# The query projection of an attention stage as one run of twelve products

## The diff under test

In the even half the first six products of the projection move from before the transposes of tile 3 to behind them. In the odd half the last six move from behind the transposes of tile 2 to before the weighing of tile 0. The products, their operands and every wait stay as they are.

```diff
@@ half_even, TensorE
                 turn_probs(i, 0, 2)
                 weigh(i, n, par, 0, 1)
-                if queries:
-                    project_q(*queries, 0, 2)
                 turn_probs(i, 0, 3)
                 if queries:
-                    project_q(*queries, 2, KD)
+                    project_q(*queries, 0, KD)
                 weigh(i, n, par, 0, 2)
```

## What the kernel has to compute

```python
q = jnp.einsum('bsd,ed->bse', x, Wq).reshape(bsz, seqlen, HQ, D)   # 32 heads of 128
k = jnp.einsum('bsd,ed->bse', x, Wk).reshape(bsz, seqlen, HK, D)   # 8 heads
v = jnp.einsum('bsd,ed->bse', x, Wv).reshape(bsz, seqlen, HK, D)
q = _rope(_rmsnorm(q, q_norm_w), pos); k = _rope(_rmsnorm(k, k_norm_w), pos)
k_all = jnp.concatenate([kc, k], axis=1)   # 512 cached keys and 128 new ones
v_all = jnp.concatenate([vc, v], axis=1)
scores = jnp.einsum('bqhd,bkhd->bhqk', q, k_all) * SCALE     # k repeated for 4 query heads
probs = jax.nn.softmax(jnp.where(valid[:, None, None, :], scores, -1e+30), axis=-1)
o = jnp.einsum('bhqk,bkhd->bqhd', probs, v_all).reshape(bsz, seqlen, HQ * D)
return jnp.einsum('bse,de->bsd', o, Wo)
```

## Baseline

| what | value |
|---|---|
| median of 3 runs | 1394.19 us |
| profiled execution: time, span | 1394.78 us, 1392.6 us |
| granted TensorE clock | 0.999 |
| TensorE busy | 1367.8 us, 98% |
| VectorE busy | 962.3 us, 69% |
| ScalarE busy | 861.2 us, 62% |
| GpSimd busy | 636.3 us, 46% |

### Its profile

One profiled execution on the slowest core, in us unless ns is written; L12 is line 12 of the kernel. 1 busy time (PEld: TensorE's weight loads), 2 busy tenths in 40 slices (PEclk: granted clock), 3 DMA queues, 4 the chain that ended last, 5 costly groups with the idle time before them and its releaser, 6 DMA issues. The chain is left out here.

```text
span 1392.6 us, 26967 instructions
## 1 busy us (share of the span) xinstructions
PE 1367.8 (98%) x7344; PEld 1152.4 (83%) x7344; DVE 962.3 (69%) x2053; ACT 861.2 (62%) x2198; POOL 636.3 (46%) x793
## 2 busy tenths in 40 slices
PE   7999999989999999999999999999999999999997
PEld 6888899977888888888888888888888888888885
DVE  5754466677667678776666787776667877666774
ACT  3432244467666667776666687766667777666664
POOL 3010200044555556555555566555556555555552
PEclk9999999999999999999999999999999999999999
DMA  6446225433222224232222334122223342222210
GB/s 222 136 130 185 80 79 180 163 129 103 54 54 54 54 68 130 86 85 55 55 56 56 86 113 116 53 56 56 56 56 115 97 119 54 55 56 56 56 52 16
DMA packets 128624, 121.20 MB, mean 87 GB/s; under 512 B 86849, under 2 KB 108482, under 8 KB 125426
## 3 DMA queue, kind: packets, MB, share of 16 engines
q1 hardware_dynamic: 119338, 81.55, 20.7%
q0 software_dynamic: 7984, 33.73, 7.6%
q10 hardware_dynamic: 1152, 4.19, 0.8%
HBM read 111.01 MB, written 13.50 MB: 89 GB/s over the span
## 5 line engine op out<-in xcount | busy, mean ns | idle before, releaser
L641 POOL TENSOR_SCALAR prob<-prob,rden 128x640 f32<-128x640 f32 x256 | 215.5, 847 | 241.1 <-DVE rden L1914 240.7
L1432 ACT CAST pt_h<-ps 128x512 fp32r<-128x512 f32 x320 | 184.4, 587 | 224.4 <-PE ps L1053 222.2
L1920 DVE TENSOR_TENSOR pt_l<-ps,pt_h 128x512 fp32r<-128x512 f32 x320 | 217.2, 688 | 129.5 <-ACT pt_h L1432 129.4
L1426 ACT ACTIVATE prob<-ps,negmax 128x640 f32<-128x640 f32 x256 | 205.9, 806 | 56.7 <-DVE negmax L1909 55.9
L1909 DVE CUSTOM_DVE_ANT_0 ps<-ps,mask,rs_q 128x640 f32<-128x640 f32 x256 | 225.9, 883 | 16.6 <-PE ps L1037 16.6
L1053 PE MATMUL ps<-ident,prob 128*128 128x128 f32 x1280 | 182.8, 273 | 1.0 <-POOL prob L641 1.0
L1053 PEld LDWEIGHTS ps<-ident,prob 128*128 128x128 f32 x1280 | 154.0, 141 | 27.0 <-POOL prob L641 1.9
L744 PE MATMUL ps<-w_h,x_hl 128*128 128x512 f32 x384 | 159.1, 414 | 0.2 <-DVE w_l L1839 0.2
L746 PE MATMUL ps<-w_h,x_hl 128*128 128x512 f32 x384 | 151.1, 393 | 0.0
L745 PE MATMUL ps<-w_l,x_hl 128*128 128x512 f32 x384 | 150.4, 392 | 0.0
L636 POOL TENSOR_TENSOR part_s<-q_raw,turn 128x512 f32<-128x512 f32 x62 | 80.0, 1290 | 109.8 <-ACT q_raw L1399 109.8
(11 more groups left out here) (273 smaller groups left out, 3217.4 us busy)
## 6 DMA issues: line engine op xcount, KB each, us to landing
kc<-in_k_cache SPq DMA_DIRECT2D x512, 32.0 KB, 1.7
vc<-in_v_cache SPq DMA_DIRECT2D x512, 32.0 KB, 1.8
x_hl<-x_scratch POOLq DMA_DIRECT2D x30, 512.0 KB, 3.8
w_raw<-in_w SPq DMA_DIRECT2D x8, 1024.0 KB, 4.9
turn<-turn_scratch SPq DMA_DIRECT2D x31, 256.0 KB, 2.7
w_raw<-in_wq POOLq DMA_DIRECT2D x6, 1024.0 KB, 6.1
w_raw<-in_wo POOLq DMA_DIRECT2D x6, 1024.0 KB, 5.6
w_gu<-in_w_gu SPq DMA_DIRECT2D x11, 512.0 KB, 3.8
```

Of the source, the lines that this page charges most:

```text
L641: pool.tensor_scalar(prob[s][:, h], prob[s][:, h], rden[:, s, h:h + 1], 1.0, ALU.mult, ALU.mult).then_inc(prob_ready, 1)
L1426: act_e.activation(prob[s][:, h], s_ps[:, h % 2, 0:KEYS], ACT.Exp, bias=negmax[:, s, h:h + 1], scale=-1.0, accum_out=den[:, s, h:h + 1]).t ...
L1432: act_e.copy(pt_h[(s + t) % 2][:], ps[:, PT[t % 2]]).then_inc(pt_high, 1)
L1920: dve.tensor_tensor(pt_l[x][:], ps[:, PT[t % 2]], pt_h[x][:].bitcast(F32), ALU.subtract).then_inc(pt_low, 1)
```

## On the chip

The edit cost 0.72% of the run time.

| kernel | median | ratio to the kernel before, 95% interval |
|---|---|---|
| before | 1393.88 us (4 runs, 1392.58 to 1394.42) | 1 |
| with the change | 1403.9 us (4 runs, 1401.79 to 1404.73) | 1.0072 [1.0059, 1.0085] |

The change costs 10.0 us by the medians. The profiled execution has a span of 1401.2 us against 1392.6 us, so 8.6 us of it can be followed in the traces. These are the lines of the page after; the instructions are the same in number.

The account below looks back on a forecast made before the run. The prediction took TensorE, busy for 98% of the span, to bound the attention. It put some 6 us of waits in plain odd halves and some 4 us in those with weight pieces at about 8 us together: 1402 us, range 1395.5 to 1409.

Parts of the forecast that it names:

- the change saves TensorE nothing: TensorE in the attention: no product and no switch between transposes and 512-column products goes away, so nothing to gain.
- the even half costs nothing and the odd half has the loss: Attention halves: nothing expected in the even half; waits in 31 odd halves make up the loss.
- the tile's transposes slip by 1.39 us: Odd half: six products now precede tile 2's transpose, which moves from 708.65 to 710.04; raw query copy slips to 712.07.
- TensorE waits 0.25 us for the rotated query: Plain odd halves, 25 of them: TensorE waits about 0.25 us where it had 0.7 us in hand, some 6 us.
- the 1.39 us from the eviction of tile 2 to the copy of the raw query: ScalarE, odd half: the copy comes 1.39 us behind the eviction, so it slips from 710.68 to 712.07.
- the six halves with weight pieces lose up to 1 us each: Six odd halves where ScalarE and VectorE also round weight pieces: up to 1 us each, some 4 us more.
- it comes to about 8 us together: Whole kernel: plain odd halves and those with weight pieces together cost about 8 us, giving 1402 us.
- The strongest way to the other side: TensorE waits only in six halves with weight pieces: about 1396 us, no change; chance 0.20 for within 0.2%.

## Review

### Why the prediction was right in its time, and where its terms were off

The main cause of the 10 us: in the odd half six of the twelve projection products moved ahead of the transposes of key tile 2, so this tile was transposed 1.35 us later (3.52 us behind the first projection product, not 2.17). ScalarE and VectorE have fixed lists, and behind the eviction of this tile (ScalarE's copy of it out of PSUM) stand an exponential, the copy of the raw query and, in some steps, pieces of weights. They now came too late for TensorE. With the exponential put behind the copy of the raw query and the weight pieces put ahead of the eviction, and the products left as the change has them, the kernel took 1391.42 us instead of 1403.9.

Point by point:

- That the change saves TensorE nothing, because a transposed tile keeps products on both sides wherever it stands. No run shows a saving above 0.3%, and none settles whether there is a small one. With the run of twelve in the even half alone the ratio was 0.9989 [0.9979, 0.9998]. With the waits taken away by two moves in ScalarE's list it was 0.9985 [0.9974, 0.9995], and with these moves alone 0.9995 [0.9986, 1.0005], which overlaps.
- That the even half costs nothing and the odd half has the loss. Right: with the odd half changed alone the kernel took 1404.87 us, a ratio of 1.0081 [1.0064, 1.0098].
- That the tile's transposes slip by 1.39 us and the raw query's copy by as much, so that TensorE waits 0.25 us for the rotated query in each of 25 plain odd halves, some 6 us in all. The mechanism was right and the size was half: there are 24 such halves (seven of the 31 have pieces, not six), the wait was 0.12 us and the 24 steps lost 2.95 us. Its own times give only 0.18 us (ready at 715.46, wanted at 715.28); the 0.25 us has no working. The term that was mis-sized is the 1.39 us from the eviction of tile 2 to the copy of the raw query. It was taken as work, but after the change the distance was 1.26 us: before it, the copy had by its times waited itself for the projection (the rows are below the list). With the six products at 1.35 us and not 1.39, everything behind the copy came 0.17 to 0.19 us earlier than forecast.
- That the six halves with weight pieces lose up to 1 us each, 4 us in all. Too low: the three steps in which pieces of the output weights (W_O) are rounded lost 1.32 us each and the three with pieces of the key, value and query weights (W_KV, W_Q) 0.64 us, 5.9 us in all. (The seventh such half, in the first step, lost as much as the first three, but that step's even half became shorter by about the same.) What the prediction left out is that VectorE has the remainders of the first pieces ahead of the remainder of tile 2, and that ScalarE rounds these pieces only behind tile 2's eviction. So with two W_O pieces there the third product of tile 2 waited 0.77 us, beside the waits for the query (0.33 us) and for the remainder of tile 4 (0.16 us); with one W_KV piece it waited 0.17 us. With the pieces rounded ahead of the eviction, these steps fell to 0.28 and 0.13 us over the kernel before.
- That it comes to about 8 us together. The two terms as written, 6 and 4 us, add up to 10 and not 8, and no reason is given for the lower total. The same steps lost 8.8 us in the profiled runs: 3 us less than forecast in the plain ones, 2 us more in those with pieces. So that 1402 us stands so near to 1403.9 is in part luck. The medians say 10.0 us.
- The strongest way to the other side, that only the halves with pieces wait, fell: the plain halves all show the wait, 0.12 us each.

The mis-sized term can be read from the kernel before. These are its last product of the projection in the odd half and the read of the exponential's accumulator, ScalarE's last work ahead of the copy of the raw query:

```profile
710.25 0.39 PE L746 MATMUL ps<-w_h,x_hl 128*128 128x512 f32 x1
```

```profile
710.46 0.20 ACT L1426 ACTIVATION_READ_ACCUMULATOR prob<-ps,negmax 128x1 f32 x1
```

The product's record ends at 710.64 and the copy starts at 710.68, 0.22 us after the start of the accumulator read. After the change, with the projection long done, the copy started 0.09 us after the same read (714.62 and 714.71). That the 0.13 us between is a wait for the projection is read from these times; no view shows it as idle.

The Trainium skill says that ScalarE, VectorE and GpSimd are strict queues in program order, and that TensorE alone can pull weight loads ahead (Perfetto Trace Analysis, section "Tensor Engine Instruction (MATMUL, LD_WEIGHTS)"). The trace agrees for ScalarE: the raw query lay ready from about 712.3 us and ScalarE, idle for 1.43 us, didn't copy it before its turn at 714.71.

### What to carry to other kernels

When work is regrouped on the engine that bounds a kernel, ask which tile now leaves that engine later, and walk the other engines' lists from that tile's eviction on: what stands behind it can slip with it, ready or not, and costs time once it slips by more than it had in hand (here 0.7 us for the rotated query). Such a regrouping should come with a new order in those lists: here two moves on ScalarE, with no gain by themselves that can be told from zero (0.9995 [0.9986, 1.0005]), took back all of the 0.7%. And before a distance between two rows is carried over as work, look whether the second row had waited for something that the change makes earlier.

### What the runs showed that was not expected

A wait shorter than the overlap of two records doesn't show as idle time. The products of 512 columns have records of 0.39 us at a distance of 0.23 us, and the 0.12 us by which TensorE stood still in each plain odd half appears in no idle column. Of all that the change added, the view of TensorE's waits (from 400 to 1375 us, after the change) has only these two lines.

```profile
PE ps L1071 <- DVE pt_l L1916: 2.6, 6, 0.6
...
PE ps L1015 <- issue: 1.2, 6, 0.2
```

The columns are us in total, times and the longest. These two sum to 3.8 us in 12 waits, all in halves with weight pieces, and 0.7 us of the first was there before the change: some 3 us against 8.6 us of longer span. The distances from start to start, added up by steps, showed the rest. The Trainium skill calls TensorE's busy time a bad measure of how near a kernel is to its limit, because matmuls are pipelined, and names two others in its place, the share of the peak rate that the kernel's products reach and the busy share of weight loads (Perfetto Trace Analysis, section "Identifying the Most-Contended Engine"). The traces agree: TensorE's busy share was 98% before and after, its busy time even rose from 1367.8 to 1371.6 us for the same products, and the share of weight loads fell from 83% to 82%.
